# The attention mask moved from TensorE to VectorE, with a subtraction on GpSimd and a new order, in a six-layer local-attention network

### What does this kernel compute?

```
def local_attention(q, k, v):          # 16 heads of 64, windows of 32 rows
    bk2, bv2 = (look(bk), look(bv))    # each window sees itself and the one before it
    mask = (it < jb) | (it > jb + w) | (jb == -1)
    sim = jnp.einsum('bhwie,bhwje->bhwij', bq, bk2) * QK_SCALE
    sim = jnp.where(mask, -jnp.finfo(sim.dtype).max, sim)
    attn = jax.nn.softmax(sim, -1)
    out = jnp.einsum('bhwij,bhwje->bhwie', attn, bv2)
...
def attn_layer(x, Wqkv, qs, ksc, Wo):
    qkv = x @ Wqkv
    q = l2norm(q) * qs                 # and k; then rotary tables on both
    out = local_attention(q, k, v)
    return out @ Wo
def ffn_layer(x, g, bln, W1, b1, W2, b2):
    xn = (x - mu) / jnp.sqrt(var + 1e-05) * g + bln
    a, gate = jnp.split(xn @ W1 + b1, 2, -1)
    return a * jax.nn.gelu(gate, approximate=False) @ W2 + b2
for i in range(DEPTH):                 # 6
    x = attn_layer(shift_tokens(x), ...) + x
    x = ffn_layer(shift_tokens(x), ...) + x
```

### What was edited?

The mask stays f32. scores no longer writes it to the banks; the first small product of each place clears it. add_mask (VectorE) reads the banks, adds the mask, which is repeated over the heads, and writes PR_buf. maximum (VectorE) reads PR_buf and leaves 16 numbers a row in one of two buffers; subtract moves to GpSimd and works on PR_buf in place; exp_scores waits for it. The bf16 tile and the two copies that filled it are gone. The instructions of all four engines in the layers are in a new order; the loops run eight rounds further, since the same n now stands for different passes on different engines, and TensorE's round holds passes n down to n - 3 where it held n and n - 1.

```diff
-BF16 = mybir.dt.bfloat16
...
-        bf = ctx.enter_context(nc.sbuf_tensor("bf", [P, 2 * 64 + P], BF16))
...
-        mx, sm_buf = take(2, 8), [take(HEADS) for _ in range(2)]
+        mx_buf, sm_buf = [take(HEADS) for _ in range(2)], [take(HEADS) for _ in range(2)]
...
-        mask_bf = bf[:, 0:128].rearrange("p (k n) -> p k n", k=2)
-        ident_bf = bf[:, 128:256]
...
-                for par in range(2):
-                    mm(e, bank(2, par).rearrange("p (h n) -> p h n", h=8), ident_bf, bc_at(mask_bf[:, 0 if b == 0 else 1, :], 1, 8), True, False)
                 for hp in range(8):
                     for w in range(WPB):
                         for par in range(2):
                             t0 = b * BLK + w * WIN
                             m = mm(e, bank(2, par)[32 * w:32 * w + 32, hp * 64:(hp + 1) * 64], QT_buf[n % 2][halves(par), hp, w * WIN:(w + 1) * WIN],
-                                   KT[halves(par), hp, t0:t0 + 2 * WIN], False, True)
+                                   KT[halves(par), hp, t0:t0 + 2 * WIN])
                 m.then_inc(sg("p_sc"), 1)
...
         def layers_pe(e):
             e.wait_ge(sg("idents"), 1)
-            for n in range(NJ + 1):
+            for n in range(NJ + 9):
+                gates2(e, n - 3)
+                weigh(e, n - 2, 2, [("v_mask", n - 1, 0), ("a_pt", n - 2, 2), ("a_o", n - 2, 1)])
+                turn_qk(e, n - 1, 2, 1, [("v_sin1", n - 1, 3), ("a_turned1", n - 1, 1)])
+                up(e, n - 3, 2, [("a_gelu", n - 3), ("a_y", n - 2, 1), ("a_v", n - 2, 3), ("v_xnf", n - 3), ("v_gated0", n - 4), ("v_gated2", n - 4)])
...
         def exp_scores(e, j, b):
             if run(j):
                 n = NBLK * j + b
-                e.wait_ge(sg("v_sub"), n + 1)
+                e.wait_ge(sg("g_sub"), n + 1)
                 e.activation(by_rows(PR_buf[n % 2]), by_rows(PR_buf[n % 2]), ACT.Exp).then_inc(sg("a_ex"), 1)
...
-        def maximum(e, j, b):
-            if run(j):
-                e.wait_ge(sg("p_sc"), NBLK * j + b + 1)
-                e.tensor_reduce(mx, both(2).rearrange("p u (h n) -> p u h n", h=8), AX, ALU.max).then_inc(sg("v_max"), 1)
-
-        def subtract(e, j, b):
-            if run(j):
-                n = NBLK * j + b
-                e.wait_ge(sg("v_max"), n + 1)
+        def add_mask(e, j, b):
+            if run(j):
+                n = NBLK * j + b
+                if n == 0:
+                    started(e)
+                e.wait_ge(sg("p_sc"), n + 1)
                 seen(e, "p_pt", n - 2)
                 e.tensor_tensor(PR_buf[n % 2].rearrange("p (h u) n -> p u h n", u=2), both(2).rearrange("p u (h n) -> p u h n", h=8),
-                                bc(mx, 2 * WIN), ALU.subtract).then_inc(sg("v_sub"), 1)
+                                bc_at(bc_at(mask_f[:, 0 if b == 0 else 1, :], 1, 8), 1, 2), ALU.add).then_inc(sg("v_mask"), 1)
+
+        def maximum(e, j, b):
+            if run(j):
+                n = NBLK * j + b
+                e.wait_ge(sg("v_mask"), n + 1)
+                seen(e, "g_sub", n - 2)
+                e.tensor_reduce(mx_buf[n % 2], PR_buf[n % 2], AX, ALU.max).then_inc(sg("v_max"), 1)
...
+        def subtract(e, j, b):
+            if run(j):
+                n = NBLK * j + b
+                e.wait_ge(sg("v_max"), n + 1)
+                e.tensor_tensor(PR_buf[n % 2], PR_buf[n % 2], bc(mx_buf[n % 2], 2 * WIN), ALU.subtract).then_inc(sg("g_sub"), 1)
+
         def start_pool(e):
             started(e)
             e.wait_ge(sg("v_dt"), TILES)
-            e.tensor_copy(mask_bf, mask_f)
-            e.tensor_copy(ident_bf, mat["ident"])
             prepare(e, 0)
-            for n in range(NJ + 1):
-                if n % NSEQ == 6 and n // NSEQ + 1 < DEPTH:
-                    prepare(e, n // NSEQ + 1)
...
+            for n in range(NJ + 9):
+                if n >= 8 and (n - 8) % NSEQ == 6 and (n - 8) // NSEQ + 1 < DEPTH:
+                    prepare(e, (n - 8) // NSEQ + 1)
+                normalise(e, n - 9, 2, 1)
+                if n == 9:
+                    late_make_pool(e, 3)
+                add_rope(e, n - 9, 3, 0)
+                subtract(e, n - 9, 0)
+                refine_root(e, n - 9, 3)
+                normalise(e, n - 9, 3, 0)
+                add_rope(e, n - 9, 3, 1)
...
```

More of the change, by code:

```diff
@@ L1972, in layers_pe @@
-                centre_x(e, n - 1, [("a_y", n - 1, 3), ("a_v", n, 1), ("v_gated2", n - 2), ("v_gated0", n - 2), ("a_gelu", n - 2), ("v_xnf", n - 2)], [("a_v", n, 1), ("v_fin", n - 2), ("v_gated1", n - 2), ("a_gelu", n - 2), ("v_xnf", n - 2)])
-                variance(e, n - 1)
-                turn_p(e, n, 0, [("v_sub", n, 1), ("a_o", n - 1, 3), ("a_pt", n - 1, 3)])
-                project_rows(e, n, 2, 1, [("a_turned1", n, 1), ("v_sin1", n, 1)])
-                weigh(e, n, 0, [("a_pt", n, 0), ("v_sub", n, 1), ("a_o", n - 1, 3)])
@@ new lines, in layers_pe @@
+                scores(e, n - 1, 3, [("a_pt", n - 1, 1), ("a_o", n - 1, 0), ("v_mask", n - 1, 2)])
+                project_out(e, n - 1, 0, [("a_v", n - 1, 2), ("v_xnf", n - 2), ("a_y", n - 2, 3), ("v_gated0", n - 3), ("v_gated2", n - 3), ("a_gelu", n - 3)])
+                down(e, n - 3, [("a_v", n - 1, 2), ("v_xnf", n - 2), ("v_gated1", n - 3), ("a_gelu", n - 3), ("v_fin", n - 4)])
+                turn_qk(e, n, 1, 1, [("v_sin1", n, 2), ("a_turned1", n, 0)])
+                turn_qk(e, n, 1, 0, [("v_sin0", n, 2), ("a_turned0", n, 0)])
@@ new lines, in layers_dve @@
+            for n in range(NJ + 9):
+                refine(e, n - 5)
+                norm_x(e, n - 5)
+                cosine(e, n - 3, 2, 0)
+                maximum(e, n - 4, 2)
+                cosine(e, n - 3, 2, 1)
+                add_mask(e, n - 4, 3)
+                sine(e, n - 3, 2, 0)
+                sine(e, n - 3, 2, 1)
+                sum_squares(e, n - 3, 2, 0)
+                if n == 3:
+                    late_make_dve(e, 4)
+                maximum(e, n - 4, 3)
+                finish(e, n - 6)
+                sum_exp(e, n - 4, 2)
+                sum_squares(e, n - 3, 2, 1)
+                if n == 3:
+                    late_make_dve(e, 5)
+                inverse_sum(e, n - 4, 2)
+                sum_exp(e, n - 4, 3)
+                cosine(e, n - 3, 3, 0)
+                inverse_sum(e, n - 4, 3)
+                sine(e, n - 3, 3, 0)
+                cosine(e, n - 3, 3, 1)
+                sum_squares(e, n - 3, 3, 1)
+                sum_squares(e, n - 3, 3, 0)
+                add_mask(e, n - 3, 0)
+                sine(e, n - 3, 3, 1)
+                if n == 4:
+                    late_make_dve(e, 7)
+                maximum(e, n - 3, 0)
+                add_start(e, n - 5)
+                gate(e, n - 5, 2)
+                cosine(e, n - 2, 0, 0)
+                sum_squares(e, n - 2, 0, 0)
+                sine(e, n - 2, 0, 0)
+                gate(e, n - 5, 0)
+                add_mask(e, n - 3, 1)
+                maximum(e, n - 3, 1)
+                sum_exp(e, n - 3, 0)
+                cosine(e, n - 2, 0, 1)
+                if n == 3:
+                    late_make_dve(e, 6)
+                inverse_sum(e, n - 3, 0)
+                sine(e, n - 2, 0, 1)
+                sum_squares(e, n - 2, 0, 1)
+                cosine(e, n - 2, 1, 0)
+                sum_squares(e, n - 2, 1, 0)
+                gate(e, n - 5, 1)
+                sine(e, n - 2, 1, 0)
+                add_attention(e, n - 4)
+                cosine(e, n - 2, 1, 1)
+                add_mask(e, n - 3, 2)
+                sine(e, n - 2, 1, 1)
+                sum_exp(e, n - 3, 1)
+                inverse_sum(e, n - 3, 1)
+                sum_squares(e, n - 2, 1, 1)
@@ L2437, in layers_pool @@
                     late_make_pool(e, 1)
                     late_make_pool(e, 2)
-                normalise_p(e, n, 0)
-                add_rope(e, n, 2, 0)
-                add_rope(e, n, 2, 1)
-                floor_sums(e, n, 2)
-                normalise_p(e, n, 1)
-                if n == 0:
-                    late_make_pool(e, 3)
-                refine_root(e, n, 2)
-                normalise(e, n, 2, 0)
-                normalise(e, n, 2, 1)
-                add_rope(e, n, 3, 0)
-                floor_sums(e, n, 3)
@@ L2451, in layers_pool @@
-                refine_root(e, n, 3)
-                add_rope(e, n, 3, 1)
-                normalise(e, n, 3, 1)
+                subtract(e, n - 9, 2)
+                add_rope(e, n - 8, 2, 0)
+                subtract(e, n - 9, 3)
+                add_rope(e, n - 8, 2, 1)
+                floor_sums(e, n - 8, 2)
+                normalise_p(e, n - 9, 2)
+                normalise_p(e, n - 9, 3)
+                refine_root(e, n - 8, 2)
+                normalise(e, n - 8, 2, 0)
+                floor_sums(e, n - 8, 3)
```

287 lines of the change are left out of this document (114 added, 173 removed).

### What does the profiler show before the change?

The page is one execution under the profiler, slowest core; times in us unless marked ns, Lnnn a source line. Parts: engine busy times, 40 slices in busy tenths (PEclk is TensorE's granted clock), DMA queues, the critical chain, the costliest instruction groups (busy, mean ns, idle before and its releaser), DMA issues.

```text
span 5179.6 us, 227335 instructions
## 1 busy us (share of the span) xinstructions
PE 4874.6 (94%) x99564; PEld 3458.3 (67%) x99564; DVE 3669.3 (71%) x5109; ACT 3182.4 (61%) x4833; POOL 3469.4 (67%) x3554
## 2 busy tenths in 40 slices
PE   5999999999999789999999999999999999999998
PEld 3778778777877556666666666666666666666665
DVE  3777777777777477777777777777777777677775
ACT  3767776776776456566655665666556555555554
POOL 2777777777677566666667766766676666666664
PEclk6999999999999899999999999999999999999999
DMA  1000000000000122322232222222322223231222
GB/s 48 3 4 4 7 3 4 8 4 3 8 4 15 35 52 60 81 58 65 66 86 64 59 61 75 60 63 65 86 65 57 55 58 81 66 81 51 60 61 58
DMA packets 154831, 238.86 MB, mean 46 GB/s; under 512 B 42746, under 2 KB 53368, under 8 KB 152952
## 3 DMA queue, kind: packets, MB, share of 16 engines
q1 hardware_dynamic: 153848, 224.32, 16.5%
HBM read 24.96 MB, written 4.19 MB: 6 GB/s over the span
## 4 chain that ended last, share of the span: by engine, by line
PE 76%; ACT 8%; issue 5%; POOL 5%; DVE 4%; POOLq 0%; DVEq 0%; ACTq 0%
PE banks L172 63%; PE banks L176 12%; ACT arena L1997 1%; ACT L2097 1%; POOL arena L2399 1%; ACT arena L2026 1%; DVE arena L2264 1%; DVE arena L2262 1%; DVE arena L2260 1%; DVE arena L2269 1%; ACT arena L2093 1%; POOL arena L1450 1%; ACT arena L2077 1%; ACT arena L2069 1%; ACT arena L2082 1%
## 5 line engine op out<-in xcount | busy, mean ns | idle before, releaser
L172 PE MATMUL banks<-arena 64*32 64x64 f32 (+7 forms) x92652 | 4078.0, 249 | 249.4 <-issue 44.9
L172 PEld LDWEIGHTS banks<-arena 64*64 64x64 f32 (+3 forms) x92652 | 2714.6, 132 | 1352.8 <-issue 858.6
L2369 POOL TENSOR_TENSOR arena<-arena 128x1024 f32<-128x1024 f32 x384 | 903.8, 2364 | 414.0 <-DVE arena L2199 414.0
L176 PE MATMUL banks<-arena 128*128 128x128 f32 x6528 | 907.1, 281 | 49.3 <-POOL arena L2399 21.7
L176 PEld LDWEIGHTS banks<-arena 128*128 128x128 f32 x6528 | 733.2, 143 | 276.4 <-issue 143.2
L2399 POOL TENSOR_TENSOR arena<-arena 128x1024 f32<-128x1024 f32 x384 | 725.9, 1906 | 18.3
L2190 DVE TENSOR_TENSOR arena<-banks,arena 128x1024 f32<-128x1024 f32 x384 | 464.3, 1209 | 247.4 <-ACT arena L1997 229.5
L2406 POOL TENSOR_TENSOR arena<-arena 128x1024 f32<-128x1024 f32 x192 | 368.9, 1922 | 341.7 <-DVE arena L2234 341.7
L2213 DVE TENSOR_REDUCE arena<-banks 128x16 f32<-128x1024 f32 x192 | 235.0, 1224 | 405.8 <-PE banks L172 397.0
L2199 DVE TENSOR_TENSOR arena<-banks,arena 128x512 f32<-128x512 f32 x768 | 490.2, 679 | 0.0
L1199 DVE SCALAR_TENSOR_TENSOR arena<-banks,arena 128x256 f32<-128x256 f32 x768 | 368.6, 480 | 152.0 <-ACT arena L964 119.2
(11 more groups left out here) (136 smaller groups left out, 4550.3 us busy)
## 6 DMA issues: line engine op xcount, KB each, us to landing
arena<-arena SPq DMA_DIRECT2D x1152, 128.0 KB
arena<-arena SPq DMA_DIRECT2D x672, 64.0 KB
arena<-in_Wqkv SPq DMA_DIRECT2D x6, 1536.0 KB, 6.7
arena<-in_Wo SPq DMA_DIRECT2D x6, 512.0 KB
outT<-arena SPq DMA_DIRECT2D x4, 512.0 KB, 3.3
arena<-outT SPq DMA_DIRECT2D x8, 256.0 KB, 4.5
outT<-arena SPq DMA_DIRECT2D x8, 256.0 KB, 2.3
arena<-in_W SPq DMA_DIRECT2D x6, 341.0 KB
```

Source lines behind the costliest of these rows:

```text
L172: return e.matmul(o, lhsT, rhs, start=start, stop=stop, skip_group_check=True)
L176: return e.transpose(o, i, mat["ident"][0:n, 0:n])
L2369: e.tensor_tensor(T1, T1, T2[i], ALU.add).then_inc(sg(f"g_rope{i}"), 1)
```

### How long did it take before?

| | |
|---|---|
| median of three runs | 5175.83 us (5172.32 to 5176.24) |
| the profiled execution's own time | 5181.43 us |
| its span | 5179.6 us |
| TensorE busy | 4874.6 us, 94% |
| VectorE busy | 3669.3 us, 71% |
| ScalarE busy | 3182.4 us, 61% |
| GpSimd busy | 3469.4 us, 67% |

### What did the forecast say?

TensorE, busy 94% of the span, was taken as the bound, with 64.4 us of work in each 69.5 us pass. From 5181.4: -100 -91 +24 -15 = 4999, forecast 4994 us from the median; 8-in-10 range 4890 to 5110.

### Did it help?

The edit saved 3.5% of the run time.

The changed kernel takes 4993.49 us (median of four runs, 4984.48 to 4995.84) against 5174.07 before (the three runs above and a fourth, 5171.18 to 5176.24): a ratio of 0.9648, 95% interval 0.9631 to 0.9665. The forecast was 4994. The sum met the time, but not its terms: three came out worse than forecast, and a gain that was not in it made up for them.

The account below looks back on a forecast made before the run.

Parts of the forecast that it names:

- Mask: TensorE's two bf16 mask products in scores go: 0.52 us a block, 192 blocks, not hidden behind anything, -100 us.
- Layer norm and gates: TensorE's waits at variance and gates01, and among the products behind gates01, go: 1.9 us a pass, -91 us.
- the two waits: TensorE's waits for ScalarE's square (variance) and scaled rows (gates01), 1.26 us a pass together, should go.
- The gates' 31 of the 91: Ten 512-wide products behind gates01, interleaved with gelu and gate, take 0.66 us a pass too long; this should go.
- New waits: Tight places of TensorE's new order, chiefly turn_qk of block 2: 0.5 us a pass, +24 us, between 0 and +158.
- turn_qk of block 2: Tightest transposes, behind GpSimd's refine_root and normalise: a 10.6 us chain against 11.1 us of products, 0.5 us left.
- VectorE gains and loses nothing: On VectorE, add_mask and maximum replace maximum and subtract at 1.21 to 1.25 us each; it stays at 51.5 us a pass.
- Fill and drain: Start and end of the layers, TensorE's loop now spanning four sequences instead of two: -15 us, between -45 and +40.
- Issue and clock: TensorE's time waiting for nothing shown, about 0.85 us a pass, and its time at the lower clock: both unchanged.
- the slower one: Rival: GpSimd paces TensorE, a late maximum delaying what turn_qk needs; period 71.7 us, time 5282 us, chance 0.08.
- the named waits: Sign in the profile after: TensorE's waits for the square and scale_x lines near zero.
- the three new durations: GpSimd's subtraction near 1.9 us (1.918 in its row), VectorE's add_mask and maximum near 1.22 us each.

Follow-up runs that it names:

- the first experiment: Changed kernel with add_attention one place earlier on VectorE, ahead of the sine of block 1, nothing else: 4929.14 us, ratio 0.9537.

### Why was the prediction right in the sum and wrong in terms?

- **Mask, -100 forecast: the term was mis-sized.** The products were priced at 0.52 us a block; the distance to the scores' start is worth 0.44. In the new order that comes out nearly whole, 82 us. In the old one half of it is given back, a third of that in gaps, and 39 are left: "they are not hidden behind anything" does not hold there.
- **Layer norm and gates, -91.** The mechanism held: the two waits are gone from the list, 54.1 us in 43 passes, or 60 of the 91 over 48. The gates' 31 of the 91 were not measured apart.
- **New waits, +24: wrong place, wrong size.** The transposes, with turn_qk of block 2 named as the tightest, wait 1.9 us in all for GpSimd's normalise. The step that failed is "VectorE gains and loses nothing": I priced its two new instructions and not what 7.7 us more of GpSimd and another neighbourhood do to an old one. It costs 60 us by the first experiment. The page of the Trainium skill titled SBUF — State Buffer, section SBUF: two separate sides, has the rule that I did not weigh: a VectorE instruction with two SBUF inputs and a GpSimd instruction that reads SBUF exclude each other for a whole instruction. The timelines agree: 0.68 and 0.69 us became 2.09 and 2.76.
- **Fill and drain, -15: wrong sign.** +16, within its bounds of -45 to +40. The first square came 33 us later, the drain gave 17 back.
- **Issue and clock, "taken as unchanged": wrong.** The terms above, with the sizes that the runs gave and the 91 as forecast, come to -82 - 91 + 60 + 16 = -97, and the span lost 190. Of the other 93, 1.9 us a pass, the profile places some 1.4. The smaller waits (issue 40.2, GpSimd's normalise 12.2, copy_k 8.2 us in 43 passes, 1.41 a pass) became 30.7 us in 45 from 1900 to 4900 us, ahead of the drain, 0.68. And of a clock of 0.99 and 0.98, between levels of 1.2 and 2.4 GHz, 2 and 4% of the time went at the lower one, which costs half of that, 1 and 2% of a period, 0.7 us on the mean of the three stretches. TensorE's rows show fewer stalls in the same stretches, and the old order with the new mask, with far more of them, has a clock of 0.91 from 2000 to 3000 us; that the missing stalls keep the clock up was not tried. The last 0.5 stays open. The eight squares at a clock of 1.00 say the same from another side: 1.06 of the 4.49 us come from passes of the kernel before with a lower clock or more stalls.
- **Rivals.** The mechanism of the slower one is real, but the new order does not meet it: it came at 5861 in the old one, with the subtraction where I had put it. The load of GpSimd was sized rightly, 47.0 to 54.7 forecast and 855 of 1000 at 65.1, about 55.7, measured.

So the errors, 18 for the mask, 36 for the waits and 31 for the fill, met a gain of 93 that I had left out. A good sum with four wrong terms is luck; the named waits and the three new durations are not.

### What carries over to other kernels?

When instructions move, price also the old ones that get new neighbours: look which VectorE instructions have both inputs in SBUF and what GpSimd runs beside them, and put them where GpSimd has short steps; here one swap of two neighbours was worth 60 us. Price removed products by the distance to the next start on their engine and then by the part alone, since here half came back, a part of it as gaps. And split a change into its part and its order before you credit either: here the part cost 13% in the old order at the place that I gave it, and the order alone gives 1.8%.

### What did the runs show of the hardware?

- In these traces a VectorE instruction with two inputs in SBUF does not run beside a GpSimd instruction on SBUF: 0.68 and 0.69 became 2.09 and 2.76 us, and one instruction over 128 partitions paid once (2.09). With an input in PSUM (1.21 to 1.23 us) or a single one (1.20 to 1.22) nothing was held up.
- It works in both directions: GpSimd's 0.22 and 0.25 us steps became 0.55 and 0.65, its add_rope 2.81 instead of 2.37.
- A gap of 0.77 us in the weight loads behind a 512-wide product was no lost time: without it the next product came no earlier (8.80 and 8.79 us).
- The scores' runs of 128 small products show gaps with nothing to wait for, 26.1 us before and 39.3 without the mask's products. They are few and long: TensorE's largest of this kind from 2000 to 5000 us are 2.8 and 3.1 us. Why was not found.
